# Two 12-head attentions: mask on TensorE, second banks for values and outputs, one normalisation on VectorE, other warm-ups

**Profile.** One profiled execution on the slowest core, in us unless ns is written; L12 is line 12 of the kernel. 1 busy time (PEld: TensorE's weight loads), 2 busy tenths in 40 slices (PEclk: granted clock), 3 DMA queues, 4 the chain that ended last, 5 costly groups with the idle time before them and its releaser, 6 DMA issues.

```text
span 629.5 us, 9138 instructions; the slowest of 8 cores (626.6 to 629.5 us)
## 1 busy us (share of the span) xinstructions
PE 522.1 (83%) x3319; PEld 401.6 (64%) x3319; DVE 441.2 (70%) x811; ACT 334.2 (53%) x697; POOL 123.2 (20%) x151
## 2 busy tenths in 40 slices
PE   2736589179998999898676698997999999989996
PEld 2413277135657999856464544995577857679995
DVE  1377976575747998756699966676576355689985
ACT  0566664522466787357556421654255344677771
POOL 0000000031600000037277722001173225000000
PEclk9955699688999999997678699998999999999999
DMA  8999999999300554400000000695000000005100
GB/s 250 338 344 341 344 343 343 343 334 341 108 2 2 176 176 176 175 2 1 1 0 1 1 1 0 187 327 189 0 3 2 3 0 1 1 11 182 73 1 16
DMA packets 9422, 80.82 MB, mean 128 GB/s; under 512 B 1281, under 2 KB 1826, under 8 KB 2466
## 3 DMA queue, kind: packets, MB, share of 16 engines
q1 hardware_dynamic: 9378, 80.23, 37.5%
HBM read 80.00 MB, written 0.23 MB: 127 GB/s over the span
## 4 chain that ended last, share of the span: by engine, by line
PE 56%; DVE 25%; ACT 6%; DMA 5%; issue 4%; DVEq 1%; POOL 1%; ACTq 0%; SPq 0%; PEldq 0%; POOLq 0%; PEld 0%
PE bank L1632 8%; PE bank L1598 8%; PE bank L309 7%; DMA slot<-in_wte 3%; DVE arena L2551 3%; PE bank L1278 3%; DVE wte_parts L489 3%; PE bank L720 2%; PE bank L709 2%; DVE wide L1742 2%; PE bank L1875 2%; PE bank L686 1%; PE bank L1871 1%; PE bank L1886 1%; PE bank L417 1%
## 5 line engine op out<-in xcount | busy, mean ns | idle before, releaser
L309 PE MATMUL bank<-resident 128*128 128x512 bf16 (+1 forms) x358 | 95.1, 400 | 28.6 <-POOL rounded L2178 10.8
L309 PEld LDWEIGHTS bank<-resident 128*128 128x128 bf16 x358 | 34.2, 104 | 71.9 <-issue 24.1
L1632 PE MATMUL bank<-split_mem 128*128 128x304 f32 x480 | 73.6, 302 | 7.7 <-DVE split_mem L1563 3.9
L1598 PE MATMUL bank<-split_mem 128*128 128x304 f32 x480 | 74.9, 304 | 1.0 <-ACT wide L1675 1.0
L1632 PEld LDWEIGHTS bank<-split_mem 128*128 128x128 f32 x480 | 68.4, 188 | 9.1 <-DVE split_mem L1563 4.8
L1598 PEld LDWEIGHTS bank<-split_mem 128*128 128x128 f32 x480 | 69.0, 188 | 1.8 <-ACT wide L1675 1.5
L461 ACT ACTIVATE slot<-slot 128x896 f32<-128x896 f32 x45 | 42.1, 938 | 7.9 <-DMA slot<-in_wte 7.9
L489 DVE TENSOR_REDUCE wte_parts<-slot 128x3 f32<-128x2688 f32 x12 | 35.3, 2950 | 13.2 <-DMA slot<-in_wte 13.2
L1753 DVE TENSOR_TENSOR split_mem<-wide,split_mem 128x608 fp32r<-128x608 f32 x48 | 37.9, 790 | 9.5 <-ACT split_mem L1664 8.9
L2192 POOL TENSOR_TENSOR arena<-arena 128x608 f32<-128x608 f32 x24 | 35.8, 1491 | 24.8 <-DVE arena L2539 15.5
L2551 DVE TENSOR_TENSOR_SCAN arena<-arena,bank 128x304 f32<-128x304 f32 x48 | 35.0, 770 | 4.3 <-ACT arena L2429 2.3
(11 more groups left out here) (385 smaller groups left out, 1150.7 us busy)
## 6 DMA issues: line engine op xcount, KB each, us to landing
slot<-in_wte SPq DMA_DIRECT2D x27, 1344.0 KB, 14.4
slot<-in_experts SPq DMA_DIRECT2D x24, 1344.0 KB, 7.9
late<-in_late SPq DMA_DIRECT2D x1, 3360.0 KB, 27.7
late<-in_wo SPq DMA_DIRECT2D x1, 1728.0 KB, 14.8
slot<-in_wte SPq DMA_DIRECT2D x3, 448.0 KB, 9.5
rest<-in_rest SPq DMA_DIRECT2D x1, 1281.0 KB, 12.6
arena<-in_patches SPq DMA_DIRECT2D x1, 912.0 KB
arena<-in_w_emb SPq DMA_DIRECT2D x1, 576.0 KB
```

The costliest lines, as they stand in the source:

```text
L309: nc.tensor.matmul(bank[:, b, first:], constants[:, 0:P], constants[:, first:], start=True, stop=True)
L1598: last = nc.tensor.matmul(bank[:, n % 4, 0:TOKENS], r32(w), r32(x), start=(i == 0), stop=(i == len(pairs) - 1))
L1632: last = nc.tensor.matmul(bank[:, y, 0:TOKENS], r32(w2[:, f, own:own + P]), r32(x), start=(e == 0 and f == 0 and i in (0, 3)), stop=(e == ...
```

**Old kernel.**

- time, median of 3 (lowest, highest): 635.62 us (634.26, 636.0)
- profiled execution: its own time, span of its slowest core: 631.23 us, 629.5 us
- busy share: TensorE, VectorE, ScalarE, GpSimd: 83%, 70%, 53%, 20%
- chain that ended last: TensorE, VectorE, ScalarE: 56%, 25%, 6%
- warm-ups in the whole kernel (L309): count, busy: 358, 95.1 us
- first of the two attentions, projection to last mix: 145.6 to 179.8 us
- second: 510.9 to 538.3 us
- granted TensorE clock, 146 to 154 us and 154 to 178 us: 0.79 and 1.00
- granted TensorE clock, 512 to 540 us: 1.00

**Task.**

```python
# layer 1: 12 heads of 16
q, k, v = (heads(query @ W.T + b) for W, b in ((Wq, bq), (Wk, bk), (Wv, bv)))
q, k = apply_rope(q), apply_rope(k)
scores = jnp.einsum('bhqd,bhkd->bhqk', q, k) / np.sqrt(HD)
scores = jnp.where(causal, -jnp.inf, scores)
out = jnp.einsum('bhqk,bhkd->bhqd', jax.nn.softmax(scores, axis=-1), v)
return merge(out) @ Wo.T + bo
# last layer, second block: 12 heads of 16, no mask
attn = jax.nn.softmax(jnp.einsum('bhnd,bhmd->bhnm', q, k) * scale, axis=-1)
x = x + merge(jnp.einsum('bhnm,bhmd->bhnd', attn, v)) @ proj_w.T + proj_b
```

**Modification.** The mask of the rotary attention is put into the score bank by a bf16 matmul of an identity with the mask, and the scores accumulate on it. Values alternate between banks 6 and 7, outputs between banks 1 and 6. VectorE normalises pair 0, GpSimd the others. TensorE's order is written out: warm-ups are 5 before the third turn and 1 before each of the last two mixes, in place of 7 ahead of the first scores, 8 ahead of the first turn and 3 at four places. ScalarE's order is written out too, with the first copy of turned probabilities ahead of the third exponential.

```diff
 SSM_WARMED = (14, 4, 20, 1, 3)
-WARMED = {"sparse": (16, 10, 4), "L3": (12, 3, 8, 5), "L1": (7, 0, 8, 3, 3), "L3f": (7, 0, 8, 3, 3)}
+WARMED = {"sparse": (16, 10, 4), "L3": (12, 3, 8, 5)}
+VALUE_BANK, MIX_BANK, MIX_WARMED = (6, 7), (1, 6), (5, 1)
 D_BANK = (4, 2)
...
                 self.w = self.w.rearrange("p (k n) -> p k n", k=KT)
+                self.ident16, self.causal16 = (c(P, n // 2).bitcast(BF16) for n in (P, SEQ))
                 self.per_group = 8 if rope else 4
-                self.pj, self.warmed = PJ_BASE[name], WARMED[name]
+                self.pj = PJ_BASE[name]
                 self.g0, self.u0, self.o0 = BASES[name]
...
                         ch.step(nc.gpsimd.tensor_scalar(self.rot_bias[:, n, :], bias, const("rot_sign"), None, ALU.mult))
+                    ch.settle()
+                    ch.do(nc.gpsimd.tensor_copy(self.ident16, ident))
+                    ch.do(nc.gpsimd.tensor_copy(self.causal16, const("causal")))
                 ch.settle()
...
                     pool.wait_ge(turned.sem, turned.freed(u))
+                    pool.wait_ge(probs.sem, probs.done(u - 1))
                     nc.gpsimd.tensor_tensor(self.p[p % 2], self.s[p], self.inverse[p].unsqueeze(2).broadcast_to([P, HEADS, SEQ]), ALU.mult).then_inc(probs.sem, 1)
...
                     u = g * PAIRS
-                    norm(u, 0)
                     norm(u + 1, 1)
...
+
+                def mask(u, b):
+                    if not self.rope:
+                        return
+                    pe.wait_ge(s_taken.sem, s_taken.freed(u))
+                    nc.tensor.matmul(bank[:, 2 + b, 0:HEADS * SEQ].rearrange("p (h t) -> p h t", t=SEQ), self.ident16,
+                                     self.causal16.unsqueeze(1).broadcast_to([P, HEADS, SEQ]), start=True, stop=False)
...
                                                     self.q[:, m, at:at + SLOT], self.kbd[b][:, img, m].rearrange("p h t -> p (h t)"),
-                                                    start=True, stop=True)
+                                                    start=not self.rope, stop=not self.rope or m == KT - 1)
                     last.then_inc(scored.sem, 1)
                 def values(u, p):
-                    pe.wait_ge(v_in.sem, v_in.done(u - 1))
+                    pe.wait_ge(v_in.sem, v_in.freed(u))
                     for img in range(2):
                         for m in range(KT):
-                            last = nc.tensor.matmul(bank[0:G3, 6, img * DIM:(img + 1) * DIM],
+                            last = nc.tensor.matmul(bank[0:G3, VALUE_BANK[p % 2], img * DIM:(img + 1) * DIM],
                                                     self.copies[:, m, 2 * p + img].rearrange("p c t -> p (c t)"),
...
                     pe.wait_ge(p_in.sem, p_in.done(u))
-                    pe.wait_ge(v_in.sem, v_in.done(u))
-                    pe.wait_ge(o_taken.sem, o_taken.done(u - 1))
+                    pe.wait_ge(v_in.sem, v_in.done(u + 1 if p == 1 else u))
+                    pe.wait_ge(o_taken.sem, o_taken.freed(u))
                     for m in range(KT):
...
                             for j in range(2):
-                                last = nc.tensor.matmul(bank[0:KD, 7, (2 * m + img) * SEQ:(2 * m + img + 1) * SEQ],
+                                last = nc.tensor.matmul(bank[0:KD, MIX_BANK[p % 2], (2 * m + img) * SEQ:(2 * m + img + 1) * SEQ],
                                                         self.vw[p][:, img, 2 * m + j, :],
...
-                def open_(g):
-                    u = g * PAIRS
-                    for p in range(PAIRS):
-                        scores(u + p, p, p % 2)
-                        warm(self.warmed[1], 0)
-                        if p + 1 < PAIRS:
-                            values(u + p + 1, p + 1)
-
-
-                def group(g):
-                    u = g * PAIRS
-                    warm(self.warmed[2], 0)
-                    turn(u, 0)
-                    for p in range(1, PAIRS):
-                        warm(self.warmed[3], 0)
-                        turn(u + p, p % 2)
-                        mix(u + p - 1, p - 1)
-                    warm(self.warmed[4], 0)
-                    mix(u + 3, 3)
-
...
                 values(0, 0)
+                mask(0, 0)
+                mask(1, 1)
+                values(1, 1)
                 pe.wait_ge(pj_taken.sem, pj_taken.done(self.per_group - 1))
-                warm(self.warmed[0], 0)
-                open_(0)
-                group(0)
+                scores(0, 0, 0)
+                values(2, 2)
+                scores(1, 1, 1)
+                values(3, 3)
+                mask(2, 0)
+                scores(2, 2, 0)
+                turn(0, 0)
+                mask(3, 1)
+                scores(3, 3, 1)
+                mix(0, 0)
+                turn(1, 1)
+                warm(MIX_WARMED[0], 0)
+                turn(2, 0)
+                mix(1, 1)
+                turn(3, 1)
+                warm(MIX_WARMED[1], 0)
+                mix(2, 2)
+                warm(MIX_WARMED[1], 0)
+                mix(3, 3)
...
                 cos, sin = (const(n).unsqueeze(1).broadcast_to([KD, GI, SEQ]) for n in ("cos", "sin"))
-                mask = const("causal") if self.rope else None
                 images = lambda x: x.rearrange("p (i t) -> p i t", t=SEQ)
...
                     psum = bank[:, 2 + b % 2, 0:HEADS * SEQ].rearrange("p (h t) -> p h t", t=SEQ)
-                    soft_shift(ch, psum, self.s[b], self.peak[b], mask).then_inc(shifted.sem, 1)
+                    soft_shift(ch, psum, self.s[b], self.peak[b]).then_inc(shifted.sem, 1)
...
+
+                def norm(u, p):
+                    dve.wait_ge(summed.sem, summed.done(u))
+                    nc.vector.tensor_tensor(self.p[p % 2], self.s[p], self.inverse[p].unsqueeze(2).broadcast_to([P, HEADS, SEQ]), ALU.mult).then_inc(probs.sem, 1)
...
                     part2(u, 0)
+                    norm(u, 0)
                     part1(u + 2, 2)
...
                     for c in range(3):
-                        last = nc.scalar.activation(self.vw_heads[b][:, :, 0::3, c], bank[0:G3, 6, 0:2 * DIM].rearrange("p (q s h d) -> p q s h d", q=4, s=2, h=3)[:, :, :, c],
+                        last = nc.scalar.activation(self.vw_heads[b][:, :, 0::3, c], bank[0:G3, VALUE_BANK[b % 2], 0:2 * DIM].rearrange("p (q s h d) -> p q s h d", q=4, s=2, h=3)[:, :, :, c],
                                                     ACT.Copy, scale=const("vmask")[:, c * HD:c * HD + 1])
...
                         last = nc.scalar.activation(zT[0:KD, m, g * GT + 2 * p * SEQ:g * GT + 2 * (p + 1) * SEQ],
-                                                    bank[0:KD, 7, 2 * m * SEQ:2 * (m + 1) * SEQ], ACT.Identity,
+                                                    bank[0:KD, MIX_BANK[p % 2], 2 * m * SEQ:2 * (m + 1) * SEQ], ACT.Identity,
                                                     bias=self.bv[:, m:m + 1] if self.rope else 0.0)
...
-                def group(g):
-                    u = g * PAIRS
-                    value(u + 2, 2)
-                    exp(u + 2, 2)
-                    value(u + 3, 3)
-                    for p in range(PAIRS):
-                        b = p % 2
-                        act.wait_ge(turned.sem, turned.done(u + p))
-                        act.wait_ge(o_sum.sem, o_sum.freed(u + p))
-                        nc.scalar.activation(self.pt[b].rearrange("p j n -> p (j n)"), bank[0:G3, 4 + b, :], ACT.Copy).then_inc(p_in.sem, 1)
-                        if p == 0:
-                            exp(u + 3, 3)
-                        else:
-                            output(g, p - 1)
-                    output(g, PAIRS - 1)
+                def take(u, b):
+                    act.wait_ge(turned.sem, turned.done(u))
+                    act.wait_ge(o_sum.sem, o_sum.freed(u))
+                    nc.scalar.activation(self.pt[b].rearrange("p j n -> p (j n)"), bank[0:G3, 4 + b, :], ACT.Copy).then_inc(p_in.sem, 1)
...
                 value(0, 0)
+                value(1, 1)
                 exp(0, 0)
-                value(1, 1)
+                value(2, 2)
                 exp(1, 1)
-                group(0)
+                value(3, 3)
+                take(0, 0)
+                exp(2, 2)
+                exp(3, 3)
+                take(1, 1)
+                output(0, 0)
+                take(2, 0)
+                output(0, 1)
+                take(3, 1)
+                output(0, 2)
+                output(0, 3)
```

**Forecast.** TensorE was taken to bound the attentions only by order, partly through filler warm-ups. Gains of 4.0 + 3.2 = 7.2 us, less 0.8 us, gave 635.6 - 6.4 = 629.2 us, range 626.2 to 632.6 us.

**Outcome.** Change in run time: -1.1%.

The changed kernel took 627.5 us (median of 4, 626.5 to 628.88) against 634.94 us of the kernel before beside it (634.24 to 636.0): ratio 0.9893, 95% interval 0.9871 to 0.9915, faster by 5.4 to 8.2 us. Forecast were 629.2 us, 626.2 to 632.6.

The account below looks back on a forecast made before the run.

Parts of the forecast that it names:

- The two stretches: From first values to last mix in the two attentions: 4.0 us shorter in the first, 3.2 us in the second, sum 7.2 us.
- The 0.8 us taken off: Deducted from the 7.2 us sum of both attentions for hand-overs and for VectorE and GpSimd running side by side.
- The mask: First attention: addition of 0.63 us a pair, 2.5 us in four, leaves VectorE; last reciprocal near 170.3 instead of 172.43 us.
- The mask's matmul: First attention, TensorE: takes over the mask addition from VectorE, about 0.2 us, running ahead.
- The step that missed: the second attention: No mask there; scores(3) no longer behind copies of values, last reciprocal near 529.4 instead of 531.06 us: 1.6 us.
- The first normalisation: Added to VectorE, about 0.65 us, but lets the first turn start while scores still run.
- The tail: Last reciprocal to last mix: 7.4 and 7.2 us become 5.5 us, a gain of 1.9 and 1.6 us.
- The way to the other side: Gaps of 0.5 to 0.7 us before turns halve the clock, tail matmuls double: 637.5 us or more; slower 0.05.

**Why the prediction was right, and where a step of it missed.**

**The main cause.** The two attentions were a chain through TensorE, part of which was warm-ups (matmuls of constants whose result nobody reads), 27 in each. The change cuts them to 7 and at the same time fills or shortens the waits that they had covered: a second bank each for values and outputs, a new order, the mask on TensorE and the first normalisation on VectorE. From the first values matmul to the last mix the first attention fell from 24.23 to 20.31 us and the second from 23.23 to 19.76 us on all eight cores: 7.4 us, of a kernel that went from 634.94 to 627.5 us (by the ratio 5.4 to 8.2 us). Neither half does it alone. With only the warm-ups cut, the stretches were 23.17 us, where the clock held, and 20.80 us, 3.5 us in sum, but in the profiled execution three of eight cores lost the clock and took 27.2 to 27.3 us in the first attention, and the kernel was slower, 638.99 us in the median of ten (ratio 1.0077). With all else changed and the old warm-ups back they were 23.56 and 22.79 us, 1.1 us in sum (ratio 0.998). So 7.4 - 3.5 - 1.1 = 2.8 us come only when both are made together. Not every warm-up on the chain of waits cost its time: the first 7 took 1.51 us on it in the first attention, and with them kept and the later ones cut the stretch was 23.17 us, just as without them.

**The size.** Forecast were 629.2 us and a gain of 6.4 us; the time of 627.5 us is inside the range of 626.2 to 632.6. The two stretches were put at 4.0 and 3.2 us shorter, and were 3.9 and 3.5. The 0.8 us taken off for hand-overs and for VectorE and GpSimd side by side is not missing from the stretches in sum. Part of the agreement is luck: the terms below were off by up to half a microsecond in both directions. (A tail of 5.5 us after 7.2 us would be 1.7 us less; the sum used 1.6.)

**The mask.** It was said that moving the addition would bring 2.5 us on VectorE, less the first normalisation there, and the last reciprocal 2.1 us earlier; it came 2.34 us earlier (16.84 to 14.50 us after the first values). Not all of that is the mask's, the banks' and the order's: with only the warm-ups cut it was at 16.20 us where the clock held, 0.64 us earlier, which the forecast had not counted. With the mask put back on VectorE alone, the reciprocal came 1.6 to 2.0 us later and the stretch was 2.9 to 4.5 us longer on all eight cores: the wait ahead of the first turn grew from 0.73 to 1.49 us, and the clock fell after it. What the forecast did not have is that the mask's move also protects the clock; by the shorter wait or by the mask's own matmuls on TensorE, these runs do not separate. The mask's matmul, put at about 0.2 us, took 0.28 (two in 0.55 us).

**The step that missed: the second attention.** Its last reciprocal was forecast 1.6 us earlier, because the last scores no longer came behind copies of values. It came 2.07 us earlier (16.02 to 13.95), and mostly for another reason: with only the warm-ups cut in the kernel before, where the last scores still came behind those copies, it was at 13.95 us already. Of that, 1.40 us came with the first 7 warm-ups still in place (14.62 us): the 8 ahead of the first turn had held back that turn, its copy on ScalarE and, behind the copy, the last exponential, which started 1.45 us after its input was ready. The other 0.67 us came with the 7. The banks count too, in the new order: with one bank each for values and outputs in the changed kernel it was 15.06 us.

**The first normalisation** was priced at 0.65 us on VectorE and took 1.09 and 0.95 us there, both inputs in SBUF, while GpSimd was spreading keys; a VectorE subtraction with one input in PSUM took 0.63 us beside the same work. Where the spread was just over, in the changed kernel with one bank each for values and outputs or with the old warm-ups back, the same normalisation took 0.63 us. The spread itself went from 7.15 to 6.36 us in the first attention, once the subtraction read PSUM, and took 7.56 us with the mask back on VectorE. There the normalisation took 0.63 us although the spread still ran, so which of the two engines is held back differs from case to case. The Trainium skill, page "SBUF — State Buffer", section "Who interferes with whom", has VectorE instructions with two SBUF inputs contend with GpSimd's reads, and those with one not: these rows agree. The price was too low, and the move still paid: on GpSimd instead, the first attention took 20.73 us, 0.4 us more.

**The tail** after the last reciprocal was forecast at 5.5 us, as a normalisation, one turn, two to three mixes and two warm-ups, and took 5.81, 1.58 and 1.40 us less than before (1.9 and 1.6 forecast). The chain there held a second turn of 0.46 us: it ran not from the last reciprocal but from the third pair's normalisation on GpSimd, through two turns, three mixes and two warm-ups. Nor do fewer warm-ups shorten it much by themselves: with only them cut it took 6.97 and 6.85 us, as the last mix waited 0.50 and 0.31 us for the copy out of the one output bank; with all else changed and the old warm-ups back, 6.65 us in both. With one bank each for values and outputs in the changed kernel it took 6.76 us in the first attention, on the two cores that kept the clock, and 6.40 us in the second.

**The way to the other side** was named rightly, that TensorE's idle time lets the clock fall, and given 0.05. In the changed kernel it did not: the longest wait is 0.72 to 0.79 us, and every core's stretch is the same within 0.03 us. But it was closer than that. The clock fell after a wait of 1.32 us (only the warm-ups cut), 1.49 us (mask back on VectorE) and 1.20 us (first normalisation back on GpSimd), and with one bank each for values and outputs on six cores after several of 0.2 to 0.5 us in the tail; waits of 1.14 us, in the first attention with the first normalisation on GpSimd, and of 1.21 us, in the kernel before, passed without it. The waits of 1.32 and 1.20 us stood on all eight cores, and five and two of them kept the clock, so no single wait decides it. The price named for it, some 7 us a tail, was about right: the worst core's tail took 12.24 us in place of 5.81. The Trainium skill, page "TensorE: Matmul & The Clock Gate", section "HAM oscillation — how this bites in real kernels", describes matmuls that run at the lower clock after a wait, and as the remedy work ordered so that the engine stays busy. The granted clock of 0.50 behind the 1.32, 1.49 and 1.20 us of idle time agrees.

**What stays open.** Ahead of the values, the projection of the first attention took 8.27, 9.95 or about 11.6 us, by how long the clock stayed low (median of the cores 8.27 before, 9.95 changed), and the stages between the attentions 328.5 to 331.1 us before and 329.0 to 332.8 changed. The code of these stages is the same in all variants, and with only the warm-ups cut they took 9.95 us on four cores and 329.4 to 331.2 us, with the old warm-ups back in the changed kernel 9.95 us on seven cores and 329.0 to 330.8 us. So they are taken as scatter and not as the change's; one profiled execution each can't exclude a share of it. It matters for the size: the mean over the cores, over 18 executions of the kernel before and 4 of the changed one, fell from 629.3 to 623.0 us, 6.3 us and not 7.4. What decides on which cores the clock falls is open too.

**What to carry to other kernels.**

A warm-up on the critical engine should be judged by what it delays and by what covers it: look for the engine's queue behind it (here an exponential behind a copy behind a turn), not only for the matmuls themselves. Before one is taken out, put real work in its place, as the second value bank let `values(1)` and the masks run ahead of the first scores, or shorten the wait that it covers; then look at the granted clock and at one stretch on every core, since the slowest core sets the time: 3.5 us gained in the stretches of five cores became 638.99 us against 634.03. Moving a small operation off the engine that another waits for can be worth more than its own duration: four additions of 0.63 us, put back, made the first attention 2.9 to 4.5 us longer.

**What the runs showed of the hardware that was not expected.**

- Idle times of TensorE of 1.2 to 1.5 us, among matmuls that kept it busy otherwise, could be followed by a granted clock of 0.50 (1.2 GHz). After 1.32 us it stayed there from about 163 to 176 us on one core, and scores went from 1.00 to 1.80 us, a mix from 1.55 to 2.67 us in another variant.
- The same program with the same idle time lost the clock on some cores only: three of eight in the first attention with the warm-ups cut, six of eight in its tail with one bank each for values and outputs, six of eight in the second with the first normalisation on GpSimd, where the stretch took 20.0, 21.2, 22.85 or 26.44 us. One look at one core would have missed it.
- Where the clock held, stretches of 20 us agreed within 0.03 us between the cores, so a quarter of a microsecond could be told in them, though whole times of one kernel scattered by 2 us and more.
